# Two-layer transformer block with a mixture of experts: each expert reads an expert-sorted list of tokens instead of every token

## The diff under test

- In layer-0 attention the chosen experts of all tokens are ranked: 17 small matmuls with a triangle and a matrix of ones (`rank_choices`) give each token its place in each expert's list. DVE (`route`) pads the lists to multiples of 128, gives every token two slots, and every tile of 128 slots its expert. 39 tiles cover any outcome.
- POOL builds each token's row (x in three bfloat16 parts, and 8 words of meta data), and writes it to its two slots in device memory by indirect transfers, also in layer-0 attention. It splits the up weights in three bfloat16 parts too.
- The expert stage takes 39 tiles of 128 rows. The number of the tile's expert is read from memory into a register, which selects the weights. Each tile is turned (3 transposes), multiplied up (24 bfloat16 matmuls of 128 columns), passed through 4 GELUs of 128 x 128, multiplied down (4 float32 matmuls), scaled by its gate, and written by an indirect transfer to one of two rows per token. The rows are then read back and added to x (`mix`).
- None of layer 1's work stands in the expert stage any more, but for turning its weights. Attention preparation of batch 0 follows the experts; that of batches 1 to 3, and the FFN of all four batches, are placed in layer-1 attention, one part per fill (6 fills per chunk). The FFN has one PSUM bank (`ps[5]`), as has the attention preparation (`ps[4]`). Layer-1 attention is unrolled.

```diff
+MT = 2 * B * T // P + E - 1
+XB, YB = 4, 4
+CUTS_AT = {-2: (0, 1), -1: (2, 3), 0: (4,), 1: (5,), 2: (6,), 3: (7,)}
+ROWS_FROM = 2
...
+        A_AT = (0, 2, 3, 4, 5, 6)
+        A_FROM = (None, 0, 24, 48)
+        B_FROM = (6, 30, 54, 78)
+        B_PARTS = 24
+
+        def shares(n, k, f, attention_share, ffn_share):
+            if n == 0:
+                return
+            at = (k + 2) * FILLS + f
+            for b in range(1, B):
+                if at - A_FROM[b] in A_AT:
+                    attention_share(b, A_AT.index(at - A_FROM[b]))
+            for b in range(B):
+                if 0 <= at - B_FROM[b] < B_PARTS:
+                    ffn_share(b, at - B_FROM[b])
...
+            def expert_rows():                                   # SP
+                sp.wait_ge(s("row_sent"), 2 * 16 * NT)
+                for j in range(MT):
+                    if j >= XB:
+                        sp.wait_ge(s("x_turned"), j - XB + 1)
+                        sp.wait_ge(s("own_set"), 2 * (j - XB + 1))
+                    sp.dma_start(x_in[:, j % XB], slots[j * P:(j + 1) * P]).then_inc(s(f"x_loaded{j % XB}"), 16)
...
+            def send_row(t):                                     # POOL
+                for w in range(2):
+                    pool.indirect_dma_start(out=slots, out_offset=bass.IndirectOffsetOnAxis(ap=slot_i[:, w, t:t + 1], axis=0),
+                                            in_=rows[:, t % 3], in_offset=None).then_inc(s("row_sent"), 16)
+
+            def send_sums():
+                for j in range(MT):
+                    pool.wait_ge(s("y_ready"), j + 1)
+                    pool.wait_ge(s("own_set"), 2 * (j + 1))
+                    pool.indirect_dma_start(out=sums, out_offset=bass.IndirectOffsetOnAxis(ap=own_i[:, j % XB], axis=0),
+                                            in_=y_out[:, j % YB], in_offset=None, bounds_check=2 * B * T - 1,
+                                            oob_is_err=False).then_inc(s(f"y_sent{j % YB}"), 16)
...
+            def experts():                                       # ACT
+                for j in range(MT):
+                    e = act.value_load(tile_i[0:1, j:j + 1], min_val=0, max_val=E - 1)
+                    if j >= 2:
+                        act.wait_ge(s("down_mm"), j - 1)
+                    act.wait_ge(s("up_mm"), j + 1)
+                    for u in range(UT):
+                        act.activation(hid[:, j % 2, u], ps[j % 2][:, u * P:(u + 1) * P], ACT.Gelu,
+                                       bias=b_up[:, bass.ds(e * UT + u, 1)]).then_inc(s("gelued"), 1)
...
+            def ffn_share(b, p):                                 # DVE
+                if p == 0:
+                    block_scales(rows_n, TB * D // QB, step)
+                if p == 1:
+                    grid_cells(rows_n, TB * D // QB, step)
+                if p == 2:
+                    grid_values(hidden[:], TB * D // QB, step)
+                if p == 14:
+                    dve.wait_ge(s("silued"), b + 1)
+                    dve.wait_ge(s("wide_moved"), 2 * TB * (b + 1))
+                    dve.tensor_tensor(hidden[:], hidden[:], up_v, ALU.mult).then_inc(s("hid_done"), 1)
+                    dve.wait_ge(s("hid_done"), b + 1)
+                    block_scales(hidden[:], NQ // QB, step)
+                if p == 15:
+                    grid_cells(hidden[:], NQ // QB, step)
+                if p == 16:
+                    grid_values(hidden[:], NQ // QB, step)
+                if 20 <= p < 20 + TB:
+                    dve.tensor_tensor(xb, xb, ps[5][:, 3 * P:4 * P], ALU.add).then_inc(s("ffn_added"), 1)
...
             def experts():                                       # PE
...
+                def up(j, e):
+                    pe.wait_ge(s("x_moved"), j + 1)
+                    if j >= 2:
+                        pe.wait_ge(s("gelued"), (j - 1) * UT)
                     for u in range(UT):
...
-                        pe.matmul(o, wup_hi[:, g * P:(g + 1) * P], hi, start=True, stop=False)
-                        pe.matmul(o, wup_hi[:, g * P:(g + 1) * P], lo, start=False, stop=False)
-                        pe.matmul(o, wup_lo[:, g * P:(g + 1) * P], hi, start=False, stop=True).then_inc(s("up_mm"), 1)
...
+                        w = w_parts[:, bass.ds(e * UT + u, 1)]
+                        o = ps[j % 2][:, u * P:(u + 1) * P]
+                        for i, (p, q) in enumerate(((0, 0), (0, 1), (0, 2), (1, 0), (1, 1), (2, 0))):
+                            ins = pe.matmul(o, w[:, :, p].rearrange("p a d -> p (a d)"), x_t[:, j % 2, q],
+                                            start=(i == 0), stop=(i == 5))
+                    ins.then_inc(s("up_mm"), 1)
+
+                def down(j, e):
+                    pe.wait_ge(s("gelued"), (j + 1) * UT)
+                    if j >= 2:
+                        pe.wait_ge(s("y_ready"), j - 1)
+                    for u in range(UT):
+                        ins = pe.matmul(ps[2 + j % 2][:, 0:D], hid[:, j % 2, u],
+                                        wdn[:, bass.ds(e * UT + u, 1)].rearrange("p a d -> p (a d)"),
+                                        start=(u == 0), stop=(u == UT - 1))
+                    ins.then_inc(s("down_mm"), 1)
...
+                turn(0)
+                for j in range(MT):
+                    expert[j] = pe.value_load(tile_i[0:1, j:j + 1], min_val=0, max_val=E - 1)
+                    if j + 1 < MT:
+                        turn(j + 1)
+                    up(j, expert[j])
+                    if j >= 1:
+                        down(j - 1, expert[j - 1])
...
-                all_experts(pe, up, None, weights_share, batch_share, down_half)
```

More of the change, by code:

```diff
@@ L43 @@
 BELOW_ONE = 1.0 - 2.0 ** -24
-UPB = 3
-UP_FREE, ROWS_FREE, DOWN_FREE = UPB, 2, TB + 1
+MT = 2 * B * T // P + E - 1
+META = 8
+XROW = KP * D // 2
+ROW = XROW + META
+NOWHERE = 4 * B * T
+XB, YB = 4, 4
+TWO23 = 2.0 ** 23
+SMALL = 7
 STORED = {"q": 16 * KP, "k": 16 * KP}
@@ L141, in kernel_body @@
         identb = sb("identb", [P, P], BF16)
+        before = sb("before", [P, P], BF16)
+        every = sb("every", [P, P], BF16)
+        chosen = sb("chosen", [P, NT + 1, E], BF16)
+        lower = sb("lower", [P, E, E])
+        counts = sb("counts", [P, 4, E])
+        reached = sb("reached", [P, MT, E])
+        tile_f = sb("tile_f", [P, 2, MT])
+        tile_i = sb("tile_i", [P, MT], I32)
+        slot_f = sb("slot_f", [P, 2, NT])
+        slot_i = sb("slot_i", [P, 2, NT], I32)
+        meta = sb("meta", [P, NT, META])
+        rows = sb("rows", [P, 3, ROW])
+        row_x = sb("row_x", [P, 2, D])
+        blank = sb("blank", [P, ROW])
+        own_f = sb("own_f", [P, XB, 3])
+        own_i = sb("own_i", [P, XB, 1], I32)
         mask = [sb("mask_q1", [P, P + WIN], BF16), sb("mask_k1", [P, P + WIN], BF16)]
@@ L193, in kernel_body, with xn_of @@
         q_s = top[:].rearrange("p i t e -> p (i t e)")[:, 0:3 * NQ // QB]
[L195 to L201, removed]
+        def xn_of(b):
+            return (xn, xn_odd)[b % 2]
         xns = [xn[:]] + [cut(i * T, T).rearrange("p (t d) -> p t d", d=D) for i in range(B - 1)]
@@ L252, in kernel_body @@
+        for n in layers:
+            for name in LAYER:
                 s(name, n)
-            for r in range(RING):
-                s(f"qk_loaded{r}", n)
-                s(f"m_loaded{r}", n)
+        for name in ONCE:
+            s(name)
         for m in "qk":
[L257 to L265, removed]
+            s(m + "_stored", 1)
@@ L276, in run_steps @@
         def run_steps(eng, n, step, first=2):
-            for k in range(-2, first + RING * n):
+            if n == 1 or eng is None:
+                for k in range(-2, NCH + 2):
+                    step(0, k)
+                return
+            for k in range(-2, first):
                 step(0, k)
-            with eng.Fori(n, (NCH - RING) // RING) as it:
+            with eng.Fori(0, (NCH - RING) // RING) as it:
                 for k in range(first, first + RING):
@@ L289, in kernel_body @@
                       for t in range(TB)] for fills in p2]
[L290 to L298, removed]
+        FILLS = len(p1[1])
+        A_AT = (0, 2, 3, 4, 5, 6)
[4 more added lines that the diff above has]
+            if n == 0:
+                return
+            at = (k + 2) * FILLS + f
[5 more added lines that the diff above has]
+                    ffn_share(b, at - B_FROM[b])
         def first_layer_batches(turn, project, split):
@@ L309, in first_layer_batches @@
                     split(b - 2)
[L312 to L347, removed]
         def alive(it, k, lag):
@@ L444, in step @@
                                          ).then_inc(s(f"m_loaded{r}", n), 16)
-                    last_shares(n, it, k, 1, lambda b, p: store_rows(1, b) if p == 14 else None)
+                    if n == 1:
+                        for b in range(1, B):
+                            if k == (A_FROM[b] + A_AT[-1]) // FILLS - 1:
```

(195 more changed lines are left out.)

536 lines of the change are left out of this document (234 added, 302 removed).

## The computation

```python
# layer 0
xn = layernorm(x)
x = x + causal_attention(xn) + moe(xn)       # 16 heads of 8
# layer 1
xn = layernorm(x)
x = x + window_attention(xn, window=32) + fp4_gated_ffn(xn)

def moe(x):                                  # E = 8 experts, U = 512, D = 128
    logits = einsum('bsd,ed->bse', x, w_router)
    top_vals, top_idx = top_k(logits, 2)
    router_weights = softmax(top_vals)
    up = einsum('eud,bsd->bseu', w_up, x) + b_up
    h = gelu(up)
    down = einsum('edu,bseu->bsed', w_down, h) + b_down
    sel = take_along_axis(down, top_idx[..., None], axis=2)
    return einsum('bskd,bsk->bsd', sel, router_weights)

def fp4_gated_ffn(x):                        # I = 352; fp4_linear quantizes x and w in blocks of 16
    return fp4_linear(silu(fp4_linear(x, w_gate)) * fp4_linear(x, w_up), w_down)
```

## The kernel as it stood

| | |
|---|---|
| timed runs | median 654.9 us (654.47 to 660.8, 3 runs) |
| profiled execution | 654.0 us, span 652.1 us |
| PE busy | 573.6 us (88%), 4777 matmuls |
| PE weight loads | 379.2 us (58%), beside the matmuls |
| DVE busy | 404.1 us (62%), 1211 instructions |
| ACT busy | 321.3 us (49%), 578 instructions |
| POOL busy | 93.4 us (14%), 338 instructions |
| chain that ended last | PE 69%, DVE 13%, issue 5%, transfers 4% |
| transfers | 33.63 MB, mean 52 GB/s |

### Profiler output for the unedited kernel

The page is one execution under the profiler, slowest core; times in us unless marked ns, Lnnn a source line. Parts: engine busy times, 40 slices in busy tenths (PEclk is TensorE's granted clock), DMA queues, the critical chain, the costliest instruction groups (busy, mean ns, idle before and its releaser), DMA issues.

```text
span 652.1 us, 14973 instructions
## 1 busy us (share of the span) xinstructions
PE 573.6 (88%) x4777; PEld 379.2 (58%) x4777; DVE 404.1 (62%) x1211; ACT 321.3 (49%) x578; POOL 93.4 (14%) x338
## 2 busy tenths in 40 slices
PE   4857689888898999999999999999949876999886
PEld 3712233333334689998899889888824333544445
DVE  8598889999951162164667466737584496465532
ACT  2615467777776254534735473546202632444443
POOL 4025432221220000000000000000011231222220
PEclk9765789999999889999999999999966987999999
DMA  6491111101104000000110011001300103111102
GB/s 235 135 318 35 40 37 51 50 30 46 50 2 164 1 1 1 1 1 2 49 50 0 0 48 48 0 0 48 121 0 26 51 27 122 51 52 51 51 3 65
DMA packets 28458, 33.63 MB, mean 52 GB/s; under 512 B 3768, under 2 KB 22016, under 8 KB 28160
## 3 DMA queue, kind: packets, MB, share of 16 engines
q1 hardware_dynamic: 28416, 33.09, 15.9%
HBM read 19.05 MB, written 13.63 MB: 50 GB/s over the span
## 4 chain that ended last, share of the span: by engine, by line
PE 69%; DVE 13%; issue 5%; DMA 4%; SPq 4%; ACT 3%; DVEq 0%; ACTq 0%
PE bank L1430 18%; PE bank L1280 8%; PE bank L1323 8%; PE bank L1258 6%; PE bank L1420 5%; PE bank L1422 4%; PE bank L1421 4%; PE bank L1219 3%; DVE bank L1016 3%; DMA q_ring<-m_rows 3%; SPq L405 2%; PE bank L1363 2%; PE bank L1191 2%; PE bank L1393 2%; DVE mx L1016 2%
## 5 line engine op out<-in xcount | busy, mean ns | idle before, releaser
L674 ACT ACTIVATE arena<-bank 128x512 f32<-128x512 f32 (+2 forms) x256 | 138.5, 564 | 109.8 <-PE bank L1258 108.6
L1280 PE MATMUL bank<-k_ring,q_ring 48*128 48x160 bf16 (+4 forms) x512 | 104.2, 290 | 56.9 <-DVE mx L1016 23.5
L1016 DVE CUSTOM_DVE_ANT_0 bank<-bank,causal 128x512 f32<-128x512 f32 (+3 forms) x256 | 119.1, 518 | 14.1 <-PE bank L1280 10.2
L1430 PEld LDWEIGHTS bank<-wdn,arena 128*128 128x128 f32 x1024 | 119.2, 192 | 3.5
L1430 PE MATMUL bank<-wdn,arena 128*128 128x128 f32 x1024 | 119.9, 275 | 0.0
L726 ACT ACTIVATE arena<-bank,b_up 128x512 f32<-128x512 f32 x128 | 84.6, 690 | 61.1 <-PE bank L1422 60.7
L1280 PEld LDWEIGHTS bank<-k_ring,q_ring 48*128 48x128 bf16 x512 | 33.2, 97 | 134.4 <-DVE mx L1016 61.1
L1286 PE MATMUL bank<-q_ring,k_ring 51*128 51x160 bf16 (+4 forms) x512 | 98.2, 277 | 1.9 <-DMA q_ring<-m_rows 1.3
L1023 DVE TENSOR_REDUCE mx<-bank 128x3 f32<-128x480 f32 (+1 forms) x96 | 55.3, 580 | 44.6 <-PE bank L1258 38.7
L1323 PE MATMUL bank<-arena,v_aug 128*32 128x160 f32 (+4 forms) x1024 | 79.3, 387 | 0.1
L1101 DVE SCALAR_TENSOR_TENSOR x<-bank,gates,x 128x128 f32 (+1 forms) x128 | 37.8, 348 | 65.4 <-PE bank L1430 63.2
(11 more groups left out here) (200 smaller groups left out, 769.1 us busy)
## 6 DMA issues: line engine op xcount, KB each, us to landing
q_ring<-q_rows SPq DMA_DIRECT2D x64, 96.0 KB, 2.3
k_ring<-k_rows SPq DMA_DIRECT2D x64, 96.0 KB, 2.3
wdn<-in_w_up SPq DMA_DIRECT2D x1, 2048.0 KB, 10.4
wdn<-in_w_down SPq DMA_DIRECT2D x1, 2048.0 KB, 7.7
q_rows<-parts SPq DMA_DIRECT2D x5, 384.0 KB, 2.6
k_rows<-parts SPq DMA_DIRECT2D x5, 384.0 KB, 2.6
q_rows<-parts SPq DMA_DIRECT2D x5, 256.0 KB, 2.8
k_rows<-parts SPq DMA_DIRECT2D x5, 256.0 KB, 2.8
```

The source lines that it names most:

```text
L674: act.activation(prob(n, k, f, 0, w), banks[(k * nf + f) % len(banks)][:, 0:w], ACT.Exp, scale=SCALE).then_inc(s("exped", n), 1)
L1016: ins = dve.tensor_tensor_reduce(out=bank[:, at:at + w], in0=bank[:, at:at + w], in1=causal[:, T - w:T], scale=1.0, scalar=LOWEST, op0=ALU ...
L1280: ins1 = pe.matmul(bank1[:, at:at + w], q_ring[lo:lo + KR, r1, h % PAIR, P * t:P * (t + 1)], k_ring[lo:lo + KR, r1, h % PAIR, hi - w:hi], ...
L1430: ins = pe.matmul(ps[4 + e % 2][:, t * D:(t + 1) * D], arena[:, (e % 2) * UT + u, t * P:(t + 1) * P], wdn[:, e * UT + u], start=(u == 0), ...
```

## A guess before measuring

The prediction took the expert stage to be bound by PE and summed 655 - 112 (experts) + 82 (layer-1 attention) + 8 (layer-0 attention) + 9 (last scatter, read-back, mixing) = 642 us, 8 times in 10 between 612 and 684.

## Timing with the edit

The kernel now needs 9.3% more time.

The changed kernel takes 718.3 us (median of 4, 714.5 to 726.3) against 654.7 us before on the same chip: ratio 1.093, interval 1.086 to 1.100. It is 9% slower.

What follows compares the result with a forecast made beforehand.

Steps and rivals of the forecast that it cites:

- The gain of the sorted list: Expert stage: 39 tiles at 135 us in place of the 247 us stage, saving 112 us.
- A tile: Expert stage: 8 down records 0.9 us, 27 bfloat16 matmuls 1.5 us, plus register load and handshakes; put at 3.5 us.
- 32 blocks of 6.3 us: Expert stage before: dense blocks of 12 x 0.23 + 32 x 0.112 us, some 202 of the 247 us.
- the term that was mis-sized most: Layer-1 attention: carrying four batches' shares instead of one takes the stage from 172 to about 254 us, plus 82.
- four shares of layer 1's work: Layer-1 attention: each batch's share costs 27 us; the one share before cost about 40 us.
- 128 us undisturbed: Layer-1 attention without shares: some 8 us a chunk, 128 us in all, PE 88% and DVE 56%.
- the exposed work of batch 0: Before layer-1 attention: normalising, projecting and storing for batch 0, 18 us exposed.
- the sum's own 254 us: Layer-1 attention stage after the change, forecast at about 254 us from 172.
- VectorE's long steps stop PE: Layer-1 attention: long DVE quantizer steps (1.64, 1.63 us) make PE wait for score reductions behind them.
- The start: Layer-0 attention: ranking, routing and row building add some 8 us.
- The exposed stretch: After the experts: last scatter, read-back and mixing 9 us; batch 0's exposed normalising, projecting and storing 18 us.
- The other side: Tiles stay at 4.5 us and shares cost 32 us each in program order: about 700 us; slower had chance 0.33.

## Looking back

### Why the prediction was wrong

The prediction was 642 us (612 to 684), faster; measured were 718.3 us. It went wrong in the costs, not in the gain.

**The main cause.** The kernel got slower because layer 1's FP4 FFN moved from a stage where three of its four batches cost 10 us each to one where each of the four costs 28 us. Without the FFN the kernel before and the changed one take the same time (0.921 and 0.922 of the kernel before). With it, the kernel before pays 51 to 52 us, the changed kernel 111 us (718.3 against 607.1 us), and the difference of about 60 us is the measured slowdown of 64 us but for the noise. Beside the dense experts, where PE was busy 243.3 of 244.6 us, three FFNs cost 29 us in all, and VectorE did their quantizing in its idle time: with those steps left out the experts took 239.7 instead of 240.0 us. In layer-1 attention VectorE's score reductions release PE's banks, and each engine runs in program order, so a quantizer step in front of a reduction stops PE. Taking the quantizer steps out saved 57 to 63 us in the changed kernel, and 14 to 19 us in the kernel before, all of it after the experts. The other half of the FFN's cost (48 to 54 us: matmuls, copies, round trips over its one bank) was not taken apart, and no run put the FFN back beside the new expert tiles, so what the place alone costs is told by leaving the work out, not by moving it.

**The gain of the sorted list was forecast rightly, but read too large.** A tile was put at 3.5 us and the saving at 112 us; a tile takes 3.25 us, the stage 126 us, and the stage is 117.5 us shorter. But that difference counts work that only moved. With the FFN out, the expert stage goes from 215 us to 126 or 127 us, which is 88 us; and the dense stage of 215 us still holds three batches of normalising and projecting. The prediction's own 32 blocks of 6.3 us, 202 us, against 126 us say about 76 us for the experts alone.

**Why even that 88 us vanished.** The change has three fixed costs, which add up to 94 us: 35 us before the experts, 35 us between them and layer 1's first scores, and 24 us inside attention (stage of 157 us before against 181 us, both without the FFN), where the attention preparation of three batches now stands instead of one. That the preparation is what costs the 24 us was not tested by itself. The 6 us between 94 and 88 are inside the intervals of the two ratios.

**Layer-1 attention: the term that was mis-sized most.** It was said to cost 27 us for each of four shares of layer 1's work in line, from 128 us undisturbed. Four FFNs alone cost 111 us, 28 each, so 27 was the FFN only; the normalising, projecting and splitting of three batches was left out of it, and without any FFN the stage still takes 181 us. The forecast added 82 us to this stage, 18 of them for the exposed work of batch 0; that makes 244 us from the 180 us that the stage had, and it took 298.5 us. (The 82 us were counted from 172 us, 8 us less than that; the sum's own 254 us would have been 74 more.) That VectorE's long steps stop PE was right: PE waited 24.4 us for score reductions, and that went with the quantizer; the price was wrong, not this mechanism.

**The start: 8 us forecast, 35 us measured.** Ranking and row building were priced by their work, not by what they wait for. One 3.9 MB store that blanks the list stood on the queue ahead of small rows that the scores need: a wait of 13.0 us, and with the store cut and put behind them the wait fell to 1.7 us and the kernel took 710.4 us, 8 us less. PE waited 8.3 us for VectorE's routing. The rest is read from the trace alone: at the end of layer 0 GpSimd built rows until 249.6 us, with three row buffers that wait for their own indirect stores to land (2.35 to 9.39 us), PE stood idle for 10.1 us until 254.1 us, and the first up matmul of the experts ran at 263.2 us.

**The exposed stretch: 27 us forecast, 36 us measured.** The last scatter, the read-back, the additions, one normalisation, projections with round trips over one bank, and a store and load through device memory are one chain; PE is busy 7.6 of 36 us in it. The mechanism was right, and the size too small by 9 us.

**The other side.** The strongest way to a slower kernel had been put at 700 us, by a tile of 4.5 us and 32 us for a share. The tile was not slow at all; the shares, and the start and the exposed stretch at 27 and 9 us above their forecast, were the reason.

**The clock stays open.** The granted clock was 0.90 in layer-1 attention before and 0.74 after. It was at half of 2.4 GHz in and behind stretches in which PE did little: 0.58 is the mean over the exposed 36 us, of which PE was busy 7.6. The Trainium skill says of this, in "TensorE: Matmul & The Clock Gate", section "What's actually happening": "the default state is throttled, and activity releases the throttle"; the traces agree, since 180 matmuls that nobody reads, put into PE's waits, raised the clock from 0.74 to 0.89. They do not show that a busy PE is enough: before the experts the clock fell to half while PE was busy throughout (last section). The kernel with those matmuls took 716.5 us against 718.3 us, so what the clock costs here is not settled: either little, or as much as those matmuls cost.

### What to carry to other kernels

Before replacing a stage by a shorter one, list what else runs in its shadow, and price that work in the place it will move to; here a stage bound by PE hid VectorE work that attention did not. Compare the stages with the shared work taken out of both (here 88 us instead of 117.5), and count the serial chain at each new boundary: sorting cost 35 us ahead of the experts and 35 us behind them. Where engines hand banks to each other, a step placed ahead of a reduction can cost nearly its whole length: here 68 us of quantizer steps cost 57 to 63 us.

### What the runs showed of the hardware that was not expected

- Matmuls whose weights a register selects were not slow here: 24 of them took 1.59 us, 0.066 us each against 0.056 estimated, and about 0.2 us a tile passed where the register is read. No run has the same matmuls with fixed addresses.
- A large store delays small ones of the same issuing engine behind it: SP's two issues of the maxima's rows, 1.63 us before, took 8.33 us behind the 3.9 MB store, which landed after 15.0 us, and PE waited 13.0 us; with the store behind them the wait was 1.7 us, and the two issues after the store took 4.21 us instead of 0.88. The Trainium skill, "DMA: Bandwidth & Descriptors", section "Queues, rings and completion order", says that one issuing engine's transfers share one ring on each DMA engine and are consumed in ring order; the wait of 13.0 us agrees.
- An indirect store of 128 rows held GpSimd 0.96 to 1.2 us and landed in a median of 2.5 us (token rows) or 2.2 us (results); one that ran beside the 2 MB load of the down weights, issued at 208.3 us, took 9.39 us.
- TensorE's granted clock can fall to half while PE is busy. At the end of layer 0, in rows of small float32 matmuls, it fell at 223 us in the kernel before, and from 213 to 214 us in the one without the FFN, where the experts then began 7.8 us later. In windows of 213 to 223 and 223 to 234 us of the first, and 203 to 213 and 214 to 236 us of the second:

```profile
213.00:223.00 10.00, 10.00 (x57) 7.30 (x56) 1.63 (x3) 2.22 (x5) 0.00 (x0) 1.00 0.01 2
223.00:234.00 11.00, 10.22 (x29) 7.54 (x28) 6.09 (x11) 3.34 (x5) 0.00 (x0) 0.54 0.00 0
203.00:213.00 10.00, 8.55 (x74) 5.15 (x74) 1.10 (x4) 5.07 (x10) 0.34 (x2) 1.00 0.18 55
214.00:236.00 22.00, 21.40 (x66) 14.81 (x66) 2.63 (x4) 3.65 (x5) 0.00 (x0) 0.50 0.00 1
```
